# Router logits per row tile, shared expert 0's outputs in the last stage, semaphore clears before the next block

**Profiler page.** One profiled execution on the slowest core, in us unless ns is written; L12 is line 12 of the kernel. 1 busy time (PEld: TensorE's weight loads), 2 busy tenths in 40 slices (PEclk: granted clock), 3 DMA queues, 4 the chain that ended last, 5 costly groups with the idle time before them and its releaser, 6 DMA issues. The chain is left out here.

```text
span 3015.5 us, 47592 instructions
## 1 busy us (share of the span) xinstructions
PE 2722.7 (90%) x15710; PEld 1999.3 (66%) x15710; DVE 1482.6 (49%) x2654; ACT 1297.0 (43%) x2923; POOL 1127.5 (37%) x1031
## 2 busy tenths in 40 slices
PE   7888899996699498889999989999998879999987
PEld 5654443433588375568888879999997647777762
DVE  5576436776211427688875337677664431111115
ACT  2463425554111136466653248888872202222220
POOL 2352225665111205335554545555551211111116
PEclk9889999998699799989999999999999879999998
DMA  2342534210499414156667764444431139999987
GB/s 95 77 93 101 158 88 94 64 33 20 173 323 321 131 43 102 26 201 236 236 244 222 227 203 174 174 179 182 182 131 63 49 101 346 341 335 340 345 256 214
DMA packets 318224, 521.87 MB, mean 173 GB/s; under 512 B 35570, under 2 KB 168562, under 8 KB 309908
## 3 DMA queue, kind: packets, MB, share of 16 engines
q1 hardware_dynamic: 290132, 450.00, 46.1%
q0 software_dynamic: 13280, 43.53, 4.6%
q10 hardware_dynamic: 14688, 26.75, 2.5%
HBM read 365.39 MB, written 129.50 MB: 164 GB/s over the span
## 5 line engine op out<-in xcount | busy, mean ns | idle before, releaser
L1878 PE MATMUL ps<-moe_blocks_xgt,moe_blocks_w 128*128 128x128 f32 (+1 forms) x3000 | 357.1, 278 | 8.0 <-DMA moe_blocks_b1s<-rb_cols 5.2
L1878 PEld LDWEIGHTS ps<-moe_blocks_xgt,moe_blocks_w 128*128 128x128 f32 (+1 forms) x3000 | 343.6, 185 | 14.2 <-issue 12.5
L2843 POOL TENSOR_TENSOR normed<-normed,xa_core_rinv 128x257 f32<-128x257 f32 (+1 forms) x256 | 260.3, 1039 | 213.9 <-DVE xa_core_rinv L2767 213.9
L1949 DVE COPY moe_blocks_y<-ps 128x512 f32<-128x512 f32 x102 | 70.6, 692 | 452.4 <-PE ps L1860 452.4
L1860 PE MATMUL ps<-moe_blocks_w,moe_blocks_ht 128*128 128x512 f32 (+1 forms) x612 | 279.4, 593 | 0.0
L644 POOL TENSOR_TENSOR sa_w<-sa_w,sa_core_rinv 128x256 f32<-128x256 f32 (+3 forms) x128 | 159.2, 1253 | 226.8 <-DVE sa_core_rinv L591 226.8
L1825 POOL COPY moe_blocks_idx<-moe_index 128x1 uint32 (+1 forms) x102 | 18.7, 183 | 528.5 <-PE ps L1851 429.5
L2823 ACT ACTIVATE normed<-normed,xa_core_nmax,xa_rq 128x257 f32<-128x257 f32 (+1 forms) x256 | 206.7, 809 | 4.2
L2442 POOL TENSOR_TENSOR normed<-normed 128x512 f32<-128x512 f32 x96 | 150.6, 1569 | 116.1 <-DVE normed L2395 116.1
L1899 ACT ACTIVATE moe_blocks_xgt<-ps 128x512 f32<-128x512 f32 x102 | 60.9, 597 | 301.1 <-PE ps L1851 301.1
L881 DVE TENSOR_REDUCE xa_nmax<-ps 128x1 f32<-128x1024 f32 x128 | 149.2, 1217 | 58.4 <-PE ps L872 58.4
(11 more groups left out here) (359 smaller groups left out, 6627.5 us busy)
## 6 DMA issues: line engine op xcount, KB each, us to landing
moe_blocks_w<-L_ffn_rw SPq DMA_DIRECT2D x79, 704.0 KB
moe_blocks_w<-L_ffn_rw SPq DMA_DIRECT2D x79, 512.0 KB
k_parts<-xa_parts SPq DMA_DIRECT2D x64, 512.0 KB
v_parts<-xa_v_parts SPq DMA_DIRECT2D x128, 256.0 KB, 2.8
xa_parts<-k_parts SPq DMA_DIRECT2D x32, 1024.0 KB
xa_core_v<-v_parts SPq DMA_DIRECT2D x32, 1024.0 KB
moe_blocks_w<-L_ffn_w SPq DMA_DIRECT2D x23, 1408.0 KB
moe_y<-moe_blocks_y ACTq DMA_DIRECT2D x102, 256.0 KB
```

The costliest lines, as they stand in the source:

```text
L1878: mm = nc.tensor.matmul(g.ps[0:fn, 2 + s % 2 + 2 * half, f * P:(f + 1) * P], w1s[s][:, k, half * F + f0:half * F + f0 + fn], xgt[:, s % 2, ...
L2843: ins = nc.gpsimd.tensor_tensor(prob[:, n % PR, lo:hi], prob[:, n % PR, lo:hi], rinv[:, n % PR, m:m + 1].to_broadcast([P, hi - lo]), ALU.mult)
```

**Timings so far.**

| | us |
|---|---|
| time, median of 3 runs (lowest to highest) | 3012.39 (3011.28 to 3021.95) |
| time of the profiled execution | 3017.26 |
| its span in the trace | 3015.5 |
| PE / DVE / ACT / POOL busy in the span | 2722.7 / 1482.6 / 1297.0 / 1127.5 |
| layer 1's route stage, first to last instruction | 2370.0 to 2461.1 |
| layer 1's routed experts | 2462 to 2939 |
| last stage (DMA share 0.71) | 2939.0 to 3015.5 |
| PE / DVE / POOL busy in the last stage | 58.1 / 41.3 / 51.4 |

**Computes.**

```python
# layer 1, flat = layer-normed rows, 1024 x 512
for p in shared:                                    # 2 experts, hidden width 352
    shared_out += relu(flat @ w1 + b1) @ w2 + b2
shared_out = shared_out / 2
logits = flat @ router_w + router_b                 # 1024 x 32
probs = softmax(logits)
topk_p, topk_i = top_k(probs, 6); topk_p /= sum(topk_p)
routed_out = sum over experts of gate * expert(flat)
x = x + shared_out + routed_out
```

**Patch.** Three things change. First, the logits of a row tile are matmuls of the output stage, issued after the tile's transposes have been copied out (in layer 0 four tiles behind, with three banks instead of four for the transposes; in layer 1 one tile behind), and the route stage starts from the finished logits. Second, shared expert 0's output products leave the route stage; its hidden activations, gates and second weights are kept to the last stage, where they accumulate in the same PSUM bank as shared expert 1's products, so that one addition per row tile serves both. Third, a stage's end no longer clears semaphores and has no barrier; the retired semaphores are cleared on POOL before the next block.

```diff
     def __exit__(self, *exc):
         if exc[0] is None:
-            self.nc.clear_and_free_semaphores(self.sems)
-            self.nc.all_engine_barrier()
+            Stage.retired.extend(self.sems)
         return self.stack.__exit__(*exc)
+
+def clear_retired(nc):
+    if Stage.retired:
+        nc.clear_and_free_semaphores(Stage.retired)
+        Stage.retired = []
+
+def open_block(nc):          # used for every block
+    clear_retired(nc)
+    return nc.Block()
...
+    def logits(self, nc, pe, t):
+        r = self.router
+        if t == 0:
+            pe.wait_ge(r.loaded, 16)
+        pe.wait_ge(self.copied, t + 1)
+        for k in range(KC):
+            nc.tensor.matmul(g.ps[:, r.bank, t * E:(t + 1) * E], g.xt[:, k, t * P:(t + 1) * P], r.w[:, k, :], ...)
...
 # output_cross0, TensorE
             for t in range(NT - 4, NT):
                 turn_row(pe, t)
+                rn.logits(nc, pe, t - 4)
+            for t in range(NT - 4, NT):
+                rn.logits(nc, pe, t)
...
 # output_cross1, TensorE
             for t in range(NT):
                 rn.turn(nc, pe, t, t)
+                if t >= 1:
+                    rn.logits(nc, pe, t - 1)
+            rn.logits(nc, pe, NT - 1)
...
 # route
-            pe.wait_ge(r.loaded, 16 if r.bias is None else 32)
-            for t in range(NT):
-                for k in range(KC):
-                    mm = nc.tensor.matmul(g.ps[:, 0, t * E:(t + 1) * E], ...)
-            mm.then_inc(made, 1)
...
-                for t in range(HALF):
-                    outputs(t)
             for k in range(top_k):
                 pe.wait_ge(spots_done, k + 1)
                 pe.wait_ge(tokens_done, k + 1)
+                if r.shared and k == 1:
+                    turn_gates()
...
-            if r.shared:
-                for t in range(HALF, NT):
-                    outputs(t)
...
-                for t in range(NT):
-                    dve.wait_ge(y_made, t + 1)
-                    nc.vector.scalar_tensor_tensor(g.x[:, t, :], g.ps[:, 4 + t % 4, :], share[:, 0:1], g.x[:, t, :], ...)
...
 # shared_experts (the last stage), TensorE
+            def first(t):
+                if t >= 4:
+                    pe.wait_ge(y_added, t - 3)
+                nc.tensor.matmul(g.ps[:, 4 + t % 4, :], kept.gt[:, t * P:(t + 1) * P], kept.b2[:, :], start=True, stop=False)
+                for f, (f0, fn) in enumerate(FCH):
+                    nc.tensor.matmul(g.ps[:, 4 + t % 4, :], kept.ht[0:fn, f, t * P:(t + 1) * P], kept.w2[0:fn, f, :], ...)
+            def last(t):
+                pe.wait_ge(h_done, NF * (t // HALF + 1))
+                for f, (f0, fn) in enumerate(FCH):
+                    mm = nc.tensor.matmul(g.ps[:, 4 + t % 4, :], ht[0:fn, f, t * P:(t + 1) * P], w2[0:fn, f, :], ...)
+                mm.then_inc(y_made, 1)
+            pe.wait_ge(kept.w2_loaded, 64)
+            for t in range(HALF):
+                first(t)
             pe.wait_ge(w1_loaded, 32)
             for u in range(HU):      # hidden products of shared expert 1
...
-            for t in range(NT):
-                ...
-                nc.tensor.matmul(g.ps[:, 4 + t % 4, :], g.ones[0:1, :], b2[:, :], start=True, stop=False)
-                for f, (f0, fn) in enumerate(FCH):
-                    mm = nc.tensor.matmul(...)
-                mm.then_inc(y_made, 1)
+            for t in range(HALF):
+                last(t)
+            for t in range(HALF, NT):
+                first(t)
+                last(t)
```

More of the change, by code:

```diff
@@ L48 @@
 class Stage:
+    retired = []
     def __init__(self, nc, name):
@@ L103, with __init__ @@
     POOL_TILES = 5
-    def __init__(self, nc, g, st, xn, rows_dram, load):
+    def __init__(self, nc, g, st, xn, rows_dram, router):
         super().__init__(nc, g, st)
-        self.xn, self.rows_dram, self.load = xn, rows_dram, load
+        self.xn, self.rows_dram, self.router = xn, rows_dram, router
         self.normed, self.turned, self.copied = st.sem("rows_normed"), st.sem("rows_turned"), st.sem("rows_copied")
@@ L132, in put @@
                              self.g.ps[:, bank, :].rearrange("p (k c) -> p k c", k=KC), ACT.Copy).then_inc(self.copied, 1)
+    def logits(self, nc, pe, t):
[4 more added lines that the diff above has]
+        for k in range(KC):
+            nc.tensor.matmul(self.g.ps[:, r.bank, t * r.experts:(t + 1) * r.experts], self.g.xt[:, k, t * P:(t + 1) * P],
+                             r.w[:, k, :], start=(k == 0), stop=(k == KC - 1))
     def store(self, sp):
@@ L503, in place @@
         return i, qb, p, (qb + 1) * P
[L505 removed]
+    with open_block(nc) as block:
         @block.sync
@@ L915, in load, with cross_attention0 @@
                              ).then_inc(sem, 16)
-def cross_attention0(nc, g, name, ctxt, wq, bq_cols, wkvt, bk_cols, bkv, wp, bp, first, rows_dram, load):
+def cross_attention0(nc, g, name, ctxt, wq, bq_cols, wkvt, bk_cols, bkv, wp, bp, first, rows_dram, router):
     NKT = CTX // P
@@ L933, in cross_attention0 @@
         with Stage(nc, name + "_out") as ou:
-            output_cross0(nc, g, ou, ot, wpt, wp_scale, bp, rows_dram, load)
+            output_cross0(nc, g, ou, ot, wpt, wp_scale, bp, rows_dram, router)
 def project_cross0(nc, g, st, first_keys, ctxt, wq, bq_cols, wkvt, bk_cols, bkv, wp, spare, packs, v, wpt, wp_scale):
@@ L1241, in _, with output_cross0 @@
             packs.turn(nc, g, pe, 0)
-def output_cross0(nc, g, st, ot, wpt, wp_scale, bp, rows_dram, load):
+def output_cross0(nc, g, st, ot, wpt, wp_scale, bp, rows_dram, router):
     o_int = st.sbuf("o_int", [P, NT, D], BF16)
@@ L1258, in output_cross0 @@
     biased = st.sem("biased")
-    rn = NextNorm(nc, g, st, st.sbuf("xn", [P, NT, D]), rows_dram, load)
-    with nc.Block() as block:
+    rn = NextNorm(nc, g, st, st.sbuf("xn", [P, NT, D]), rows_dram, router)
+    with open_block(nc) as block:
         @block.sync
@@ L1263, in _ @@
             sp.dma_start(bps[:, :], bp.partition_broadcast(P)).then_inc(b_loaded, 16)
-            rn.load(sp)
+            rn.router.load(sp)
             rn.store(sp)
@@ L1275, in turn_row @@
         def turn_row(pe, t):
-            if t >= 4:
-                pe.wait_ge(rn.copied, t - 3)
-            rn.turn(nc, pe, t, 4 + t % 4)
+            if t >= 3:
+                pe.wait_ge(rn.copied, t - 2)
+            rn.turn(nc, pe, t, 4 + t % 3)
         def project(pe, t):
@@ L1372, in _ @@
                     rn.root(nc, act, t - 4)
+                if t >= 6:
+                    rn.put(nc, act, t - 6, 4 + (t - 6) % 3)
             put(act, NT - 1)
@@ L1375, in _, with __init__ @@
                 rn.root(nc, act, t)
-                rn.put(nc, act, t - 4, 4 + t % 4)
-            for t in range(NT - 4, NT):
-                rn.put(nc, act, t, 4 + t % 4)
+                rn.put(nc, act, t - 2, 4 + (t - 2) % 3)
+            for t in range(NT - 2, NT):
+                rn.put(nc, act, t, 4 + t % 3)
 class RouteLoads:
-    def __init__(self, st, a, experts, wr, bias, shared, b2_rows):
+    def __init__(self, st, a, experts, wr, bias, shared, b2_rows, bank):
+        self.bank, self.bias_loaded = bank, st.sem("bias_loaded")
         self.a, self.wr, self.bias, self.shared, self.b2_rows, self.experts = a, wr, bias, shared, b2_rows, experts
@@ L1476, in hidden, with turn_gates @@
                 mm.then_inc(h_made, 1)
[L1478 to L1481, removed]
-                for f, (f0, fn) in enumerate(FCH):
-                    mm = nc.tensor.matmul(g.ps[:, 4 + t % 4, :], ht[0:fn, f, t * P:(t + 1) * P], r.w2[0:fn, f, :],
-                                          start=False, stop=(f == NF - 1))
-                mm.then_inc(y_made, 1)
-            pe.wait_ge(r.loaded, 16 if r.bias is None else 32)
-            for t in range(NT):
-                for k in range(KC):
-                    mm = nc.tensor.matmul(g.ps[:, 0, t * E:(t + 1) * E], g.xt[:, k, t * P:(t + 1) * P], r.w[:, k, :],
-                                          start=(k == 0), stop=(k == KC - 1))
-            mm.then_inc(made, 1)
+            def turn_gates():
+                pe.wait_ge(gated, 2 * top_k - 1)
+                for t in range(NT):
+                    mm = nc.tensor.transpose(g.ps[0:E, 3 - 2 * (t // HALF), t % HALF * P:(t % HALF + 1) * P], gates[:, t, :],
+                                             g.ident[:, :])
+                mm.then_inc(gates_turned, 1)
             if r.shared:
@@ L1544, in _ @@
                 for half in range(2):
-                    nc.scalar.activation(gt[0:E, half * 512:(half + 1) * 512], g.ps[0:E, 3 * half, :], ACT.Copy,
+                    nc.scalar.activation(gt[0:E, half * 512:(half + 1) * 512], g.ps[0:E, 3 - 2 * half, :], ACT.Copy,
                                          scale=float(NSH)).then_inc(gt_done, 1)
@@ L1656, in _, with shared_experts @@
             nc.vector.tensor_copy(block_row[:, :], g.ps[0:1, 2, 0:blocks]).then_inc(put, 1)
-            if r.shared:
-                dve.wait_ge(tables, 3)
```

(85 more changed lines are left out.)

79 lines of the change are left out of this document (32 added, 47 removed).

**Effect.** Faster: a run takes 1.7% less time than it did.

| | us |
|---|---|
| time after, median of 4 runs (lowest to highest) | 2965.47 (2963.07 to 2967.51) |
| time before in the same comparison, median of 4 (lowest to highest) | 3016.39 (3011.28 to 3021.95) |
| ratio after / before | 0.9831, 95% interval 0.9807 to 0.9854 |
| profiled execution after, its span | 2967.51, 2965.7 |

The kernel is 51 us faster (3016.39 - 2965.47), and the spans differ by 49.8 us. Read against the range, 2946 to 2982, and the forecast of 2963, the time is where it was expected.

A forecast was written before the change was run, and what follows sets the result against it. The prediction took the kernel as serial, an all-engine barrier closing every stage, so time saved inside one is saved in full. Terms: -6 -6 -26 +2 -13 = -49, so 2963 us, range 2946 to 2982.

The forecast's parts named there:

- Shared expert 0's outputs leave the route: Layer 1's route: frees VectorE from its 5.58 us wait and removes nearly the whole 20.5 us tail, 26 us together.
- The last stage takes these matmuls in: Last stage: 21 us of added matmuls, about 5 in the weight wait, others in idle TensorE time; 2 us added.
- The way to a slower kernel that the prediction named: Last stage bound by TensorE at half clock, 21 us counting as 42, trailing logits taking 10 more: near 3015 us.
- Layer 1's logits move into the output stage: VectorE starts 13.8 us earlier but waits for the ranking behind the hidden products; gain about 6 us, 2.5 given back.
- Layer 0's logits move into the output stage: 13.8 us of logit matmuls leave the route; last tiles trail the transposes, giving back 7 us; gain about 6.
- The stage ends lose drain, clear and barrier: Each of 30 removed stage ends costs 0.4 to 0.5 us from first drain to last semaphore: minus 13 us.
- cost nothing visible: The semaphore clears, staying on POOL alone, were to cost nothing visible.

The follow-up runs named there:

- second trace: The changed kernel run once more with no edit, beside the kernel before on another chip: median 2967.50 us, ratio to before 0.9831.

**Why the prediction was right, and which of its terms were off.**

The main cause of the gain is that shared expert 0's output products left layer 1's route stage, where the engines stood in line for them, and entered a last stage in which TensorE had idle time. With them alone back in the route the last addition to the residual came 23.9 us later in the trace and the median was 2993.5 us against 2965.5. The 30 stage ends are the second part (13.9 us in the trace with barriers and clears back, 12.8 us between medians on one chip with the barriers alone back), the logits the third (9.6 us in the trace, 12.0 us between medians).

The sizes are less sure than the order. Against the first trace of the changed kernel the three add up to 47.4 us of the 49.4 by which the last addition starts earlier (3010.7 against 2961.3). Against its second trace (last addition at 2965.0) they are 20.2, 10.2 and 5.9 us, 36.3 of 45.7. The medians of the three runs lie 28.1, 23.2 and 12.0 us above the changed kernel's 2965.5, which adds up to 63 us, more than the 51 gained. The order is the same each time; whether the three help or hinder each other isn't shown.

Term by term:

- **Shared expert 0's outputs leave the route, forecast -26 us: -24.7.** VectorE's wait for the index matmuls fell from 5.58 to 0.81 us, 4.8 less, and the routed experts start 1.9 instead of 21.8 us after the index copy, 19.9 less.
- **The last stage takes these matmuls in, forecast +2 us because most were to fall into TensorE's idle time: +2.9.** From its first VectorE instruction to its last addition it took 71.7 us before and 74.6 after. TensorE's busy time in it grew by 16.6 us (58.1 to 74.7), less than the 21 us of the forecast, since the granted clock was 0.96 over the stage where it had been 0.89 and 0.85 in the two halves of the stage before. At a granted clock of 1.00, 49 matmuls took 20.60 us, so the 48 added ones are worth an estimated 20 us, and the 112 that were there already got some 4 us shorter. Almost all of that replaced idle time, but none is left: TensorE is busy 74.68 of 74.80 us, and the chain that ended last is nearly all TensorE, where it was GpSimd's gathers. The way to a slower kernel that the prediction named, a last stage bound by TensorE at half clock, came true in its first half. The second half did not: the clock was 0.96 of 2.4 GHz over the stage.
- **Layer 1's logits move into the output stage, forecast -6 us at the ranking: -5.9.** VectorE could start 11.2 us earlier than with the logits in the route, but at the ranking 5.9 were left. The ranking matmuls stand behind six hidden products, which start when the weights land, 5.3 us into the stage (4.5 by the forecast). With the ranking issued after three of them, VectorE's wait fell from 15.08 to 5.00 us and the ranking came 10.4 us earlier.
- **Layer 0's logits move into the output stage, forecast -6 us (13.8 saved, 7 given back where the last tiles trail): -3.7 with the logits alone moved.** This is the mis-sized term. The output stage got 10.1 us longer, not 7: from its first addition it was 34.1 us to the read of the logits, and 24.0 us to the start of the logit matmuls with these back in the route. 40 of the 64 matmuls trailed the last transpose, for 8.54 us at 0.21 us each. They trail because layer 0's logits are issued four tiles behind the transposes, where layer 1's, one tile behind, left 16 to trail for 1.93 us; layer 0 with a shorter distance was not tried. Nor is it shown that these 3.7 us reach the end, as the forecast took for granted of every stage: with the logits back in the route nothing of them was left at layer 1's output stage (2332.9 against 2332.8 us), but executions scatter by as much there: two traces lay 3.5 us apart at layer 0's output stage after the same instructions (734.6 before, 731.1 with the stage ends back).
- **The stage ends lose drain, clear and barrier, forecast -13 us: -13.9 in the trace.** 30 ends at 0.46 us, as the 0.4 to 0.5 us from the first drain to the last semaphore said. The forecast did not part barrier from clear. Up to the index copy, barriers and clears back cost 11.1 us and the barriers alone 7.2, so most of it is the barrier, and a clear ahead of a barrier adds about 0.1 us. Where they stand now, the clears are not free either, though the forecast had them cost nothing visible: in the last stage GpSimd's first gather starts 1.5 us after VectorE's first instruction (2888.17 and 2886.66), where it was 0.6 us before (2939.61 and 2939.00) and is 0.6 us again with barriers and clears back (2901.23 and 2900.6). It doesn't lengthen that stage, which TensorE bounds.
- **Not foreseen: 3 us in the routed experts.** From the index copy to the last stage the lead grew by 23.2 us, and the removed tail explains 19.9. The rest is of the size of the scatter: in six traces of five kernels without that tail the stretch took 475.5 to 481.6 us, and 475.5 and 478.0 us in the two traces of the very same changed kernel. The first of these, to which the other runs are compared above, is the shortest of the six, so it adds 2 to 6 us to what stands for a part at the last addition.

Left open: with barriers and clears back the median of four runs was 23 us above the changed kernel's, while its own trace, of the fastest of the four, shows 13.9. The changed kernel itself was not run beside it. The run with the barriers alone, beside the changed kernel on one chip, supports about 13 for them. The clears ahead of a barrier account for about 4 us more in the traces; whether they cost more in other executions, or that chip differs, isn't settled. That the forecast met the time within 3 us is partly luck. Its terms, as measured, add up to -45.3 us (-24.7, +2.9, -5.9, -3.7, -13.9) where -49 was forecast; the other 4 us or so of the 49.4 by which the last addition starts earlier are of the size of the scatter.

One small wait is new. In layer 0 the route used to load ScalarE's table for the exponential while the logits were made; now both start together, the load takes 1.28 us, and VectorE waits 0.46 us for the exponential. The Trainium skill, "ScalarE: Activation LUTs", section "What ACT_TABLE_LOAD costs", gives about 1283 ns for the load, and the trace agrees with its 1.28 us; the drain that the section adds to it cannot be told apart here, since ScalarE stood idle ahead of the load.

**What to carry to other kernels.**

Where all engines leave a stage together, work that others wait for in one stage is worth moving to a stage in which its engine has idle time; count that idle time first, for once it is filled (here 0.1 us of 74.8 is left) the next microsecond moved there can be expected to cost a microsecond. When a result is made earlier, look for the next queue that it meets: 11.2 us won at the logits were 5.9 us at the ranking, because TensorE's instructions ahead of it had not moved. A barrier with its clear looks like nothing at 0.46 us, and 30 of them were about a quarter of the gain here. And compare traces at several places, not only at the end: stretches that no edit touched differed by up to 6 us between traces, as much as some of the parts looked for.

**What was not expected of the hardware.**

The program issues 32 logit matmuls per layer in float32, and the trace holds two records with a weight load each for every one of them, 64 in all; times and counts are by record. Logit matmuls of 8 and of 32 columns took the same time, 13.79 us for 64 in layer 0 and 13.73 us in layer 1, with the weight loads busy for nearly as long (13.73 us in layer 0's window). So the columns didn't set their price, and the 128x128 weight load in float32 that each of them has most likely did: 0.21 us each at a granted clock of 0.50, which is 1.2 GHz.

The same matmuls took 0.98 us for eight, 0.12 us each, where they were put between transposes right after the dense products of layer 1's output stage, and 0.21 us each at the end of layer 0's output stage, whose window from 743 to 761 us has a mean clock of 0.57. Both windows of the changed kernel, the granted clock third from the end:

```profile
2340.00:2354.00 14.00, 12.86 (x107) 12.10 (x105) 7.44 (x21) 6.04 (x13) 6.42 (x4) 1.00 0.40 151
...
743.00:761.00 18.00, 15.75 (x80) 15.62 (x80) 3.99 (x11) 2.98 (x6) 0.00 (x0) 0.57 0.16 59
```

In the route of the kernel before, TensorE was busy with them for 13.99 of 14.00 us while the granted clock was 0.50. The Trainium skill, "TensorE: Matmul & The Clock Gate", section "Part 1: The HAM clock gate (the "warmup" mystery)", names 1.2 and 2.4 GHz as the two levels. The trace agrees: the granted clock is 0.50 where such a matmul takes 0.21 us and 1.00 where it takes 0.12 us.
